# Two transformer layers on one core: layer 1's query, key and value projections of groups 12 to 15 done for two groups at a time

### What is the reference?

```python
# layer 1, attention: b = 2, t = 512, c = 256, 16 heads of 16
qkv = x @ w_qkv + b_qkv
q, k, v = jnp.split(qkv, 3, axis=-1)
scores = jnp.einsum('bhqd,bhkd->bhqk', q, k) * d ** (-0.5)
scores = jnp.where(causal, scores, -jnp.inf)
out = jnp.einsum('bhqk,bhkd->bhqd', jax.nn.softmax(scores, axis=-1), v)
x = x + out.transpose(0, 2, 1, 3).reshape(b, t, c) @ w_proj + b_proj
```

### Which lines change?

Groups 12 and 13 are projected together in the step that projected group 12, and groups 14 and 15 together in the step that projected group 14; the steps that projected 13 and 15 project nothing. A product has 384 columns instead of 192. A tile fills one bank, two tiles one after the other T0, two T2; TensorE projects at places 0, 3, 4 and 7, VectorE takes at places 1, 4, 5 and 8 with two operations each, and ScalarE splits the pair's first group at places 9 and 10 (the second group at 7 and 9 of its own step). The buffer `qkv` goes from two slots to three.

```diff
+TWO = (GROUPS, GROUPS + TPB, GROUPS + TPB + 2)
+TWO_AT, TWO_TAKEN_AT, TWO_SPLIT_AT = (0, 3, 4, 7), (1, 4, 5, 8), (9, 10)
+def two_bank(g, t):
+    return (T0, T1)[t % 2] if g == GROUPS else (T0, T0, T2, T2)[t]
+def slot_of(g):
+    return g % 2 if g < GROUPS else g % 3
+def in_two(g):
+    return g in TWO or g - 1 in TWO
...
-        QKV = [sb(f"qkv{s}", [P, 3, TPB * HPG, HD]) for s in range(2)]
+        QKV = [sb(f"qkv{s}", [P, 3, TPB * HPG, HD]) for s in range(3)]
...
-            def project_two(t):
+            def project_two(g, t):
+                taken, col = 2 * (TPB - 1) * TWO.index(g), GW * column_of(g)
...
+                if t == 1 and g > GROUPS:
+                    pe.wait_ge(two_taken, taken + 2)
+                if t == 2:
+                    pe.wait_ge(mT_taken, 2 * g - 2)
...
+                if t == 3:
+                    pe.wait_ge(two_taken, taken + (4 if g == GROUPS else 6))
+                tile = TPB * batch_of(g) + t
                 for k in range(CH):
-                    mm = product(PS[:, (T0, T1)[t % 2], 0:2 * GW], [w[:, k, t * P:(t + 1) * P] for w in XT],
-                                 [w[:, k, 0:2 * GW] for w in WQKV], start=(k == 0), stop=(k == CH - 1))
+                    mm = product(PS[:, two_bank(g, t), 0:2 * GW], [w[:, k, tile * P:(tile + 1) * P] for w in XT],
+                                 [w[:, k, col:col + 2 * GW] for w in WQKV], start=(k == 0), stop=(k == CH - 1))
...
+                elif g + 1 in TWO[1:]:
+                    pe.wait_ge(two_taken, 2 * (TPB - 1) * TWO.index(g + 1) + 4)
                 elif g % GROUPS < GROUPS - 1:
                     pe.wait_ge(qkv_taken, 4 * g + 6)
                 turn(KS[g % 2], 1, T0, kT_ready)
...
                 elif p == 0 and i < GROUPS - 1:
-                    pe.wait_ge(qkv_taken, 4 * g + 8)
+                    pe.wait_ge(qkv_taken, 4 * g + (12 if g + 1 in TWO[1:] else 8))
...
-                    if has_a and u in (0, 1):
+                    if has_a and u in (0, 1) and not in_two(m + 2):
                         project(m + 2, 0, u)
+                    if m + 2 in TWO[1:] and u in TWO_AT:
+                        project_two(m + 2, TWO_AT.index(u))
...
-                    if has_a and u in (3, 4):
+                    if has_a and u in (3, 4) and not in_two(m + 2):
                         project(m + 2, 1, u - 3)
...
-                    if has_a and u in (1, 5):
+                    if has_a and u in (1, 5) and not in_two(m + 2):
                         take_qkv(m + 2, u // 4)
+                    if m + 2 in TWO[1:] and u in TWO_TAKEN_AT:
+                        take_two(m + 2, TWO_TAKEN_AT.index(u))
...
-                    if has_a and u in SPLIT_AT:
-                        split_hi(m + 2, SPLIT_AT.index(u))
+                    places = TWO_SPLIT_AT if m + 2 in TWO[1:] else SPLIT_AT
+                    if has_a and u in places:
+                        split_hi(m + 2, places.index(u))
```

More of the change, by code:

```diff
@@ L400, in rope_sum, with split_from, k_hi, q_lo @@
             return ROPED[s][:, :, rows, :], ROPED[s][:, :, rows, :], ROT[:, :, rows, :], ALU.add
-        def k_hi(layer, s):
-            src = QK[s] if layer else ROPED[s]
+        def split_from(g):
+            return QK[slot_of(g)] if g >= GROUPS else ROPED[g % 2]
+        def k_hi(g):
+            s, src = g % 2, split_from(g)
             k2 = KS[s][:, :, :].rearrange("p r (a b d) -> p r a b d", a=2, b=2)[:, :, :, 0, :]
             return k2, src[:, 1].unsqueeze(2).broadcast_to([P, TPB * HPG, 2, HD])
-        def q_lo(layer, s):
-            src = QK[s] if layer else ROPED[s]
+        def q_lo(g):
+            s, src = g % 2, split_from(g)
             return QS[s][:, :, 2 * HD:3 * HD], src[:, 0], QS[s][:, :, 0:HD].bitcast(F32), ALU.subtract
-        def k_lo(layer, s):
-            src = QK[s] if layer else ROPED[s]
+        def k_lo(g):
+            s, src = g % 2, split_from(g)
             return KS[s][:, :, HD:2 * HD], src[:, 1], KS[s][:, :, 0:HD].bitcast(F32), ALU.subtract
@@ L534, in project @@
                     mm.then_inc(qkv_ready, 1)
-            def project_two(t):
-                g = GROUPS
+            def project_two(g, t):
+                taken, col = 2 * (TPB - 1) * TWO.index(g), GW * column_of(g)
                 if t == 0:
                     pe.wait_ge(qT_taken, 2 * g - 1)
-                    features_there(norm_fill(2, 0, 1) + 1)
+                    features_there(norm_fill(2, batch_of(g), 1) + 1)
                     pe.wait_ge(wsplit_lo, 6)
-                if t > 1:
-                    pe.wait_ge(two_taken, 2 * t - 2)
+                    pe.wait_ge(qkv_taken, 4 * g)
+                if t == 1 and g > GROUPS:
+                    pe.wait_ge(two_taken, taken + 2)
+                if t == 2:
+                    pe.wait_ge(mT_taken, 2 * g - 2)
+                    if g == GROUPS:
+                        pe.wait_ge(two_taken, taken + 2)
+                if t == 3:
+                    pe.wait_ge(two_taken, taken + (4 if g == GROUPS else 6))
+                tile = TPB * batch_of(g) + t
                 for k in range(CH):
-                    mm = product(PS[:, (T0, T1)[t % 2], 0:2 * GW], [w[:, k, t * P:(t + 1) * P] for w in XT],
-                                 [w[:, k, 0:2 * GW] for w in WQKV], start=(k == 0), stop=(k == CH - 1))
+                    mm = product(PS[:, two_bank(g, t), 0:2 * GW], [w[:, k, tile * P:(tile + 1) * P] for w in XT],
+                                 [w[:, k, col:col + 2 * GW] for w in WQKV], start=(k == 0), stop=(k == CH - 1))
                 mm.then_inc(qkv_ready, 1)
@@ L908, in _ @@
                     for j in range(2):
-                        project_two(2 * (n - 22) + j)
+                        project_two(GROUPS, 2 * (n - 22) + j)
                 if n in (24, NEXT_TURNED_IN[0]):
@@ L997, in take_qkv @@
             def take_qkv(g, unit):
-                layer, i, s = g // GROUPS, g % GROUPS, g % 2
+                layer = g // GROUPS
                 dve.wait_ge(qkv_ready, 2 * g + unit + 1)
@@ L1012, in take_qkv, with take_two @@
                 bias = BQKV[:, col:col + GW].rearrange("p (a w) -> p a w", a=3).unsqueeze(2)
-                dve.tensor_tensor(QKV[s][:, :, rows, :].rearrange("p a (t h) d -> p a t (h d)", t=2),
+                dve.tensor_tensor(QKV[slot_of(g)][:, :, rows, :].rearrange("p a (t h) d -> p a t (h d)", t=2),
                                   got.rearrange("p t (a w) -> p a t w", a=3),
                                   bias.broadcast_to([P, 3, 2, HPG * HD]), ALU.add).then_inc(qkv_taken, 2)
-            def take_two(t):
-                dve.wait_ge(qkv_ready, 2 * GROUPS + t + 1)
+            def take_two(g, t):
+                dve.wait_ge(qkv_ready, 2 * g + t + 1)
                 if t == 0:
[L1021 to L1024, removed]
+                    dve.wait_ge(stack_lo, 3 * g - 3)
+                    dve.wait_ge(stack_hi, 2 * g - 2)
+                    dve.wait_ge(v_stacked, g - 1)
+                    dve.wait_ge(rope_part, 6 * GROUPS)
                     dve.wait_ge(rows_in, 64)
                 if t == TPB - 1:
-                    dve.wait_ge(two_taken, 2 * TPB - 2)
+                    dve.wait_ge(two_taken, 2 * (TPB - 1) * (TWO.index(g) + 1))
                 for s in range(2):
[L1029 to L1032, removed]
+                    col, first = GW * s, GW * column_of(g + s)
+                    ins = dve.tensor_tensor(QKV[slot_of(g + s)][:, :, HPG * t:HPG * (t + 1), :]
+                                            .rearrange("p a h d -> p a (h d)"),
+                                            PS[:, two_bank(g, t), col:col + GW].rearrange("p (a w) -> p a w", a=3),
+                                            BQKV[:, first:first + GW].rearrange("p (a w) -> p a w", a=3), ALU.add)
                     if t == TPB - 1:
@@ L1054, in split_first_hi @@
                 dve.wait_ge(zeroed, 1)
-                dve.tensor_copy(*k_hi(0, 0)).then_inc(stack_hi, 1)
+                dve.tensor_copy(*k_hi(0)).then_inc(stack_hi, 1)
             def split_first_lo():
@@ L1059, in split_first_lo @@
                 dve.memset(QS[0][:, :, 3 * HD:3 * HD + 2].bitcast(F32), 0.0).then_inc(stack_lo, 1)
-                dve.tensor_tensor(*q_lo(0, 0)).then_inc(stack_lo, 1)
-                dve.tensor_tensor(*k_lo(0, 0)).then_inc(stack_lo, 1)
+                dve.tensor_tensor(*q_lo(0)).then_inc(stack_lo, 1)
+                dve.tensor_tensor(*k_lo(0)).then_inc(stack_lo, 1)
             def take_qT(g, p):
@@ L1399, in _ @@
                     for j in range(2):
-                        take_two(2 * (n - 22) + j)
+                        take_two(GROUPS, 2 * (n - 22) + j)
                 if n in (24, 25):
@@ L1468, in split_hi @@
             def split_hi(g, part):
-                layer, s, n = g // GROUPS, g % 2, TPB * HPG
-                src = QK[s] if layer else ROPED[s]
+                layer, s, n, src = g // GROUPS, g % 2, TPB * HPG, split_from(g)
```

(8 more changed lines are left out.)

### What does the profiler show before the change?

One profiled execution on the slowest core, in us unless ns is written; L12 is line 12 of the kernel. 1 busy time (PEld: TensorE's weight loads), 2 busy tenths in 40 slices (PEclk: granted clock), 3 DMA queues, 4 the chain that ended last, 5 costly groups with the idle time before them and its releaser, 6 DMA issues.

```text
span 518.7 us, 9465 instructions
## 1 busy us (share of the span) xinstructions
PE 497.6 (96%) x3244; PEld 382.7 (74%) x3244; DVE 362.3 (70%) x983; ACT 330.9 (64%) x581; POOL 259.4 (50%) x311
## 2 busy tenths in 40 slices
PE   5899999999999999999999999999999999899997
PEld 5876655765755468888888988896677777568886
DVE  4687777777787567848766567789878778727642
ACT  4447677777678775564458463446977775776642
POOL 6245354323323145757797678425553243346781
PEclk9799999999999999999999999999999999999999
DMA  8300010000000011222222222200001000001331
GB/s 259 123 2 1 1 32 1 1 1 1 32 30 30 2 62 61 93 92 92 92 91 84 71 92 74 81 0 2 1 2 32 1 31 2 2 32 61 92 102 40
DMA packets 10558, 24.69 MB, mean 48 GB/s; under 512 B 1680, under 2 KB 3216, under 8 KB 10512
## 3 DMA queue, kind: packets, MB, share of 16 engines
q1 hardware_dynamic: 10224, 23.83, 14.1%
q10 hardware_dynamic: 288, 0.26, 0.1%
HBM read 23.04 MB, written 1.05 MB: 46 GB/s over the span
## 4 chain that ended last, share of the span: by engine, by line
PE 80%; DVE 10%; ACT 3%; issue 3%; POOL 1%; DVEq 0%; ACTq 0%
PE psum L471 16%; PE psum L473 15%; PE psum L472 15%; PE psum L640 10%; PE psum L678 8%; PE psum L655 8%; PE psum L553 5%; DVE maxes L1080 3%; PE psum L477 2%; ACT probsT L1492 1%; PE psum L617 1%; DVE masked_scores L1085 1%; DVE xT_lo L988 1%; DVE bn_stats L942 1%; DVE q_stack L1097 1%
## 5 line engine op out<-in xcount | busy, mean ns | idle before, releaser
L1492 ACT ACTIVATE probsT<-psum 128x512 f32<-128x512 f32 (+1 forms) x216 | 122.9, 583 | 64.8 <-PE psum L655 63.2
L1697 POOL TENSOR_TENSOR we_lo<-stage_w,we_hi 128x768 fp32r<-128x768 f32 x46 | 85.2, 1853 | 61.8 <-ACT we_hi L1568 61.5
L1080 DVE TENSOR_REDUCE maxes<-psum 128x1 f32<-128x512 f32 x128 | 85.8, 686 | 32.8 <-PE psum L640 31.7
L640 PE MATMUL psum<-kT,qT 128*128 128x512 f32 (+3 forms) x256 | 95.0, 399 | 5.5 <-DVE maxes L1080 2.7
L655 PE MATMUL psum<-qT,kT 128*128 128x512 f32 (+3 forms) x256 | 89.1, 382 | 2.0 <-ACT probsT L1492 1.5
L1085 DVE CUSTOM_DVE_ANT_0 masked_scores<-psum,causal_mask 128x128 f32<-128x128 f32 (+3 forms) x128 | 58.9, 488 | 29.6 <-PE psum L640 29.0
L471 PE MATMUL psum<-xT_hi,we_hi 128*128 128x512 f32 x184 | 74.0, 402 | 0.0
L640 PEld LDWEIGHTS psum<-kT,qT 128*128 128x128 f32 x256 | 45.4, 190 | 38.1 <-DVE maxes L1080 22.0
L1788 POOL TENSOR_TENSOR h_lo<-probsT,h_hi 128x512 fp32r<-128x512 f32 x45 | 59.3, 1318 | 27.5 <-ACT h_hi L1591 27.5
L473 PE MATMUL psum<-xT_hi,we_lo 128*128 128x512 f32 x184 | 72.7, 395 | 0.0
L472 PE MATMUL psum<-xT_lo,we_hi 128*128 128x512 f32 x184 | 72.4, 393 | 0.0
(11 more groups left out here) (196 smaller groups left out, 995.9 us busy)
## 6 DMA issues: line engine op xcount, KB each, us to landing
stage_w<-in_stream_w SPq DMA_DIRECT2D x46, 384.0 KB, 2.9
stage_qkv<-in_wqkv SPq DMA_DIRECT2D x2, 768.0 KB, 5.4
b_qkv<-in_bqkv SPq DMA_DIRECT2D x2, 384.0 KB, 5.3
out<-resid SPq DMA_DIRECT2D x6, 128.0 KB, 2.9
resid<-in_x SPq DMA_DIRECT2D x2, 256.0 KB, 4.4
resid<-in_x SPq DMA_DIRECT2D x1, 512.0 KB, 5.3
stage_wo<-in_wo SPq DMA_DIRECT2D x2, 256.0 KB, 5.0
b_o<-in_bo SPq DMA_DIRECT2D x2, 128.0 KB, 5.4
```

The costliest lines, as they stand in the source:

```text
L640: mm = pe.matmul(PS[:, bank, column:column + keys], QT[g % 2][:, h // 2, qt * P:(qt + 1) * P], KT[g % 2][:, h, 0:keys], start=True, stop=True)
L1080: dve.tensor_reduce(MX[g % 2][:, h, qt:qt + 1], got, AX.X, ALU.max).then_inc(s1_reduced, 1)
L1492: act.activation(PT[:, first:first + n, q0:SEQ], got, ACT.Exp, scale=SCALE).then_inc(exp_done, 1)
L1697: pool.tensor_tensor(WE[n % WRING][1][:, :], stage_w[n % 2][:, :], WE[n % WRING][0][:, :].bitcast(F32), ALU.subtract).then_inc(we_lo, 1)
```

### What were the times without the change?

| | before |
|---|---|
| median of 3 runs | 518.87 us (518.66 to 520.58) |
| profiled execution, its own time | 520.44 us |
| its span | 518.7 us |
| TensorE busy | 497.6 us, 96% |
| VectorE busy | 362.3 us, 70% |
| ScalarE busy | 330.9 us, 64% |
| GpSimd busy | 259.4 us, 50% |
| chain that ended last | TensorE 80%, VectorE 10%, ScalarE 3%, issue 3% |
| mean granted TensorE clock | 0.993 |

### What was expected?

TensorE was taken to set the pace in layer 1's attention steps. The terms -2.5 (products), +0.6 (late splits), +1.2 (second steps) and +0.1 (takes) summed to -0.6 us, so 518.3 us, range 516.5 to 521.0 us.

### What happened to the run time?

The kernel needs nearly the same time, 0.45% more.

| | before | after |
|---|---|---|
| median | 519.98 us (20 runs) | 522.99 us (20 runs) |
| ratio after to before | | 1.0045, 95% interval 1.0031 to 1.0059 |
| profiled execution: its own time, its span | 520.44, 518.7 us | 524.18, 522.5 us |
| TensorE busy | 497.6 us, 3244 matmuls | 498.8 us, 3196 matmuls |
| VectorE, ScalarE, GpSimd busy | 362.3, 330.9, 259.4 us | 363.5, 331.0, 259.3 us |

The kernel became slower. The ratio, 0.45%, stands for 2.3 us; the two medians are 3.0 us apart. By design 48 matmuls are gone, and the other engines' busy times hardly moved, so the loss is not added work.

The account below looks back on a forecast made before the run.

Parts of the forecast that it names:

- The wide products save 2.5 us: Layer 1 attention: 48 products of 384 columns replace 96 of 192, each saving 0.05 us, 2.5 us at most.
- The late split costs 0.6 us: First turns of groups 12 and 14: one more exponential ahead delays each, the longer step hides part; 0.6 us for both.
- Each emptied step gives back 0.6 us of what it saves: Each pair's second step: TensorE would need 11.5 us, ScalarE has 11.1, waits remain; 0.6 us each, 1.2 in all.
- The takes cost 0.1 us: VectorE's two half takes need 0.06 us more, eight times, 0.5 us, mostly in slack; 0.1 us in the sum.
- The strongest way to the other side: Late splits stall 1.2 us each, ScalarE-bound second steps lose 1.5 each, takes 0.5: +3.4, giving 522.3 us; no own chance.

### Why was the prediction wrong?

The forecast was 518.3 us, 0.6 us faster than before; the kernel came out 2.3 us slower, with a median of 522.99 us. Of the 4.7 us between the two figures 1.1 us is the base: the forecast started from 518.87 us, a median of three runs, and 20 runs have 519.98. Most of the rest is that the costs of the rearrangement, put at 1.9 us against a saving of 2.5, were 4.9 us.

Some words first. VectorE *takes* a projection's columns out of PSUM. The *loaded* steps are the two attention steps that now project two groups each, 12 and 13, then 14 and 15; the *emptied* steps are the two behind them, which project nothing. ScalarE and GpSimd *split* a group's q and k into high and low parts, and TensorE then *turns* (transposes) them; the *late split* is that for groups 12 and 14 ScalarE does its part two places later for q and one place later for k. The *early split* is a run of the changed kernel in which these two groups are split from data a step older, at the old places, so that nothing waits for the projection.

**The main cause** of the measured outcome is that taking two groups' projections in one attention step and none in the next costs 4.9 us of lost overlap between the engines, to save 2.5 us of TensorE's products. The four changed attention steps took 63.55 us instead of 61.13, in two traces of the changed kernel alike (+2.42 and +2.41). The 4.9 us split as follows:

| cause | us | how it is known |
|---|---|---|
| the late split of groups 12 and 14 | 1.9 | +2.42 us on the four steps falls to +0.54 with the early split |
| the emptied steps don't shrink by what left them | 2.1 | they shrink by 3.3 of 5.4 us, with the early split |
| the rest, in the two loaded steps | 0.9 | they grow by 3.8 instead of 2.9 us, with the early split |

*The wide products save 2.5 us.* No run isolates this step, and nothing in the traces speaks against it. In the first step with a pair, the chain of waits of the kernel after has the wide products follow each other after 0.17 us, where 192 columns took 0.11 before:

```profile
379.61 0.17 PE psum L493
379.78 0.17 PE psum L494
379.95 0.17 PE psum L495
```

*The late split costs 0.6 us, together with the delay that the longer step hides.* This is the first step that failed, by a term three times too small: it cost 1.9 us. The mechanism was the right one: the first turn of each pair's first group had 0.1 us of slack. But the forecast counted only the exponential that comes ahead of the k half and let the longer step hide part of it. With the late split alone, in the kernel before, the kernel took 521.27 us against 519.98, TensorE waited 0.71 us at the turn in each of the two steps, and the four steps were 1.3 us longer in all. In the changed kernel it waited 0.99 and 0.98 us, so the longer step hid nothing and added to it. The chain there is: last take on VectorE at 385.68 us, behind a score reduction; q half on ScalarE at 386.07, which waited 0.17 us for that take; an exponential; k half at 387.08; low halves on GpSimd until 389.26; turn at 389.31. The last take is late because the fourth tile's products stand right ahead of a block of 1.0 us of products with the values, in which TensorE produces no scores: VectorE stood 2.05 us before that reduction, where it had stood 0.90 us before the same one in the kernel before. With both halves of the split moved ahead of the exponential, in the changed kernel, the wait shrank from 0.99 to 0.51 us and the four steps by 0.95 us in all.

*Each emptied step gives back 0.6 us of what it saves.* This step failed too, by a term that was about half the true one: the two emptied steps fall short of their saved products by 2.4 us in the changed kernel and by 2.1 with the early split, not by 1.2. The forecast compared TensorE's remaining 11.5 us with ScalarE's 11.1 us of busy time and added a little for waits. But the steps stop following TensorE long before either sum. With a third of two projections left in the kernel before (3.6 us of products out) step 3 took 13.32 us; with a sixth left (4.5 us out), 13.21; with nothing left, 13.32 in the changed kernel and 12.95 with the early split. For step 5 the four were 15.62, 15.47, 15.43 and 15.46 us. The lengths of step 3 differ mainly by their first operation, VectorE's short one on the split maxima, which took 0.83, 0.82, 1.01 and 0.65 us; counted from its end, step 3 is 12.49, 12.39, 12.31 and 12.30 us long, against 13.77 before. Neither VectorE nor ScalarE has that much work in it: in step 3 of the changed kernel VectorE was busy 11.20 and ScalarE 10.96 of the 13.32 us.

The traces also show where in the step the time is lost: ahead of the turn of k's stack, which is the stretch that the products were taken from. It starts at 396.37 us in the kernel before and at 396.05 us in the kernel after:

```profile
396.37 0.46 PE L553 MATMUL psum<-ident_r,k_stack 128*128 128x128 f32 x4
...
396.05 0.46 PE L583 MATMUL psum<-ident_r,k_stack 128*128 128x128 f32 x4
```

From there to the end of step 3 it is 8.53 us in both (and 11.49 us in both for step 5). From the start of step 3 to that turn it is 4.79 us instead of 6.07, though 2.6 us of products are gone. The longest wait in it is TensorE's for the split maxima, 0.57 us in the changed kernel (0.50 with a third of the products left, 0.59 with a sixth; none is listed before the change). A shorter one for an exponential follows, listed with 0.16 us in the run with the early split. That the products had filled these waits is read from the traces; which link would have to be shortened first wasn't tried.

*The takes cost 0.1 us.* The takes themselves are as forecast, two halves in 0.62 us for one of 0.56. But the two loaded steps lose 0.9 us for which the forecast had no term. With the early split, 0.8 us of it (0.36 and 0.42) comes between the start of the step and the block of products with the values behind the fourth tile, and in that part TensorE stands 0.21 us for ScalarE's cast of the turned queries in each step, which it did not do before. From that block on TensorE keeps its old times. The block and the last of the step's scores in the kernel before, then in the changed kernel with the early split:

```profile
383.45 1.07 PE L678 MATMUL psum<-probsT,v_stack 128*32 128x512 f32 x8
390.05 0.40 PE L640 MATMUL psum<-kT,qT 128*128 128x512 f32 x1
...
384.24 1.06 PE L710 MATMUL psum<-probsT,v_stack 128*32 128x512 f32 x8
390.83 0.39 PE L672 MATMUL psum<-kT,qT 128*128 128x512 f32 x1
```

They start 6.60 and 6.59 us apart, although VectorE stands 2.04 us within the second pair. So VectorE's stand costs TensorE time here only by the take behind it, where a split waits for that. What makes up the rest of the 0.9 us stays open; no run isolates it.

*The strongest way to the other side*, two late splits of 1.2 us, two emptied steps losing 1.5 us, and 0.5 us of takes, was nearer: 2.4, 3.0 and 0.5 us against 1.9, 2.1 and 0.9 us measured, each somewhat off, and its reason for the emptied steps, that ScalarE bounds them, is not what they show. It was put down as the unlikely case, yet each of its parts had a row behind it.

### What carries over to other kernels?

Merging two narrow products into a wide one is worth its saving only if the work can stay spread: when one step of a pipeline takes the work of two, the heavy step lengthens by all of it, and the light one shrinks only until the waits between engines that the work had filled come to the surface. Find that length first, by leaving work out of a step until the time stops following (here near 13 us, with VectorE and ScalarE busy for some 11 of them). Compare the stretch that the work left with the rest of the step, as a busy share over the whole step doesn't show where it is short. And when a take moves later, follow its chain link by link to the next use: a slack of 0.1 us over three engines means that nearly every delay arrives in full.

### What did the runs show of the hardware?

The chain's time of one fp32r product at the full clock was 0.11 us at 192 columns, 0.12 at 256, 0.17 at 384 and 0.23 at 512. From 256 on it grows with the columns; at 192, the one narrower width here, it is hardly less than at 256, and 192 columns twice cost 0.22 us where 384 at once cost 0.17.

A VectorE operation on 128 x 8 numbers (the split of maxima) takes 0.17 us, and took 1.01 us at 391.26 in the changed kernel, ending at 392.27. GpSimd ran this beside it, until 392.24:

```profile
390.38 1.86 POOL L1734 TENSOR_TENSOR we_lo<-stage_w,we_hi 128x768 fp32r<-128x768 f32 x1
```

In the kernel before the same operation took 0.83 us and ended at 391.13, with GpSimd's ending at 391.09. In all eight traces this operation began while GpSimd's was running and ended within 0.04 us of its end; at the ends of the other changed steps it took 0.16 to 0.18 us. By the Trainium skill, "SBUF — State Buffer", section "Who interferes with whom", VectorE in a two-port mode, which a tensor_scalar can enter, and GpSimd share a pair of ports as an exclusive lock, and the one that comes second waits for the other's whole instruction; the traces agree. So the late split had an indirect price: it also pushed GpSimd's long operation later over VectorE's short one, from 0.83 to 1.01 us (to 1.00 with the late split alone, and 0.65 without it in the changed kernel), and TensorE's wait of 0.57 us comes right behind it.

The granted clock fell to 0.50 (1.2 GHz) for 6.8 us in one trace of the changed kernel and cost 3.05 us, and in the other trace of the same kernel it did not. Before it fell, TensorE had stood 1.30 us for a mask of GpSimd's, which it does in the kernel before too, without a fall.
